# Attention with relative positions and experts on one core: two score banks per maximum, corner blocks as the fixed side, turned maxima one step later

### Which function is being tuned?

```python
q, k, v = proj(Wq, bq), proj(Wk, bk), proj(Wv, bv)       # B=2, H=16, S=2048, HD=16
idx = jnp.clip(pos[None, :] - pos[:, None], -20, 20) + 20
attn1 = jnp.einsum('bhqd,bhkd->bhqk', q, k)
attn2 = jnp.einsum('bhqd,qkd->bhqk', q, rel_k[idx])
attn = jax.nn.softmax((attn1 + attn2) / scale, axis=-1)
w1 = jnp.einsum('bhqk,bhkd->bhqd', attn, v)
w2 = jnp.einsum('bhqk,qkd->bhqd', attn, rel_v[idx])
x = layernorm(x + (w1 + w2) @ Wo.T + bo)
# experts: the same two experts for all tokens of a sequence
h = gelu(x @ W1[e] + b1[e]);  out = sum_e cw[e] * (h @ W2[e] + b2[e])
out = layernorm(layernorm(out + x) * gamma + beta)       # final norms
```

### Which lines change?

The parts are these. Two neighbouring banks of the ring that hold plain first-pass jobs of one chunk are taken by one `tensor_reduce` that gives two maxima (`together`, `take_two`). GpSimd splits the corner blocks as they were loaded, without VectorE's transpose; the split block is then the fixed side (weights) of the corner matmul, with zeros about it, and the one 32-column `pick` is the moving side. The plan moves each "r" job with all jobs behind it to the following steps, spread over up to three of them, and `places_of` puts an "r" that leads a step behind both `second` calls. The counts of `PLAN_B` and `PLAN_A` are changed.

```diff
--- before.py
+++ after.py
@@ -452,9 +452,8 @@
         vs = sb("vs", [P, 2, QT * HG * VW + 2 * (HP - VW)], F32)
         near = sb("near", [P, 2, HG * TPC, WIN], F32)
         side = sb("side", [HP * PARTS, 2, HG * TPC, HP], F32)
-        corner = sb("corner", [HP * PARTS, 2, HG * TPC, HP], F32)
-        cparts = sb("cparts", [HP * PARTS, 2, 2, HG * TPC, HP], BF16)
-        pick = sb("pick", [HP * PARTS, 2, P], BF16)
+        cparts = sb("cparts", [HP * PARTS, 2, HG * TPC, P + HP], BF16)
+        pick = sb("pick", [HP * PARTS, HP], BF16)
         band_rows = sb("band_rows", [P, 2, 3, RW], F32)
         pr = sb("pr", [P, PRB, HG, CH], F32)
         pw = sb("pw", [P, HG, S], F32)
@@ -481,7 +480,7 @@
              "rows_copied", "max_taken_off", "load_held",
              "rel_turned", "rel_added")]
         s_near = [sem(f"near_loaded{i}") for i in range(2)]
-        s_side, s_corner, s_split, s_pick = sem("side_loaded"), sem("corner_turned"), sem("corner_split"), sem("pick_ready")
+        s_side, s_split, s_pick = sem("side_loaded"), sem("corner_split"), sem("pick_ready")
         SIDES = 16 * 2 * PARTS
         s_wrote = [sem(f"rows_written{i}") for i in range(2)]
         block = ctx.enter_context(nc.Block())
@@ -576,14 +575,25 @@
                     k = len(jobs) - 1
                 steps.append([jobs.pop(0) for _ in range(min(k, len(jobs)))])
             assert not jobs, jobs
+            turned = [i for i, mine in enumerate(steps) if any(job[0] == "r" for _, _, job in mine)]
+            if turned:
+
+                i = turned[0]
+                k = [job[0] for _, _, job in steps[i]].index("r")
+                left = steps[i][k:] + [one for mine in steps[i + 1:] for one in mine]
+                steps[i] = steps[i][:k]
+                each = -(-len(left) // min(QT - 1 - i, 3))
+                for j in range(i + 1, QT):
+                    steps[j], left = left[:each], left[each:]
+                assert not left
             return steps
 
-        PLAN_B = plan([4, 4, 5, 5, 6], (0, AT_B + K1, JB[K1:]), (0, AT_C, JC[:EARLY]))
+        PLAN_B = plan([5, 5, 5, 6], (0, AT_B + K1, JB[K1:]), (0, AT_C, JC[:EARLY]))
         PLAN_B0 = plan([6], (0, AT_B + len(JWT), JB0), (0, AT_C, JC[:EARLY]))
         PLAN_C1 = plan([4, 5, 5], (0, AT_C + EARLY, JC[EARLY:LATE]))
         PLAN_C2 = plan([5], (0, AT_C + LATE, JC[LATE:]), (1, AT_A, JA[:AHEAD]))
         PLAN_C2_END = plan([5], (0, AT_C + LATE, JC[LATE:]))
-        PLAN_A = plan([4] * 8 + [5], (1, AT_A + AHEAD, JA[AHEAD:]), (1, AT_B, JB[:K1]))
+        PLAN_A = plan([4] * 3 + [5], (1, AT_A + AHEAD, JA[AHEAD:]), (1, AT_B, JB[:K1]))
         NONE = [[] for _ in range(QT)]
 
         V_CUT = (TPC, NT)
@@ -655,7 +665,7 @@
                 sp.dma_start(near[:, i, :, 0:HP],
                              bass.AP(edge.tensor, edge.offset, [[SIDE, P], [P * SIDE, HG * TPC], [1, HP]])).then_inc(s_near[i], 16)
                 if last or qc:
-                    hold(s_corner, val(go, QC, qc))
+                    hold(s_split, val(go, 4 * QC, 4 * qc))
                 for j in range(PARTS):
                     sp.dma_start(side[HP * j:HP * j + HP, 0, :, :],
                                  bass.AP(edge.tensor, edge.offset, [[SIDE, HP], [P * SIDE, HG * TPC], [1, HP]])).then_inc(s_side, 16)
@@ -841,8 +851,9 @@
                     if TPC * qc <= qt < TPC * (qc + 1):
                         place = P * qt - CH * qc + edge * (P - HP)
                         for h in (2 * pair, 2 * pair + 1):
-                            mm = pe.matmul(st[:, h, place:place + HP], pick[:, edge, :],
-                                           cparts[:, qc % 2, edge, TPC * h + qt - TPC * qc, :],
+                            first = HP * (1 - edge)
+                            mm = pe.matmul(st[:, h, place:place + HP],
+                                           cparts[:, qc % 2, TPC * h + qt - TPC * qc, first:first + P], pick[:, :],
                                            start=False, stop=True, skip_group_check=True)
                 mm.then_inc(s_st, 1)
 
@@ -868,12 +879,10 @@
 
             def places_of(mine):
 
-                kinds = [job[0] for _, _, job in mine]
-                if "r" not in kinds:
-                    return (1, 2, 4)
-                end = kinds.index("r")
-                begin = max([k + 1 for k, (_, _, job) in enumerate(mine) if job in CLOSING and k < end], default=min(1, end))
-                return (begin, max(begin, end - 1), end)
+                if mine and mine[0][2][0] == "r":
+                    return (0, 0, 1)
+                end = [k + 1 for k, (_, _, job) in enumerate(mine) if job in CLOSING]
+                return (end[0], end[0] + 1, end[0] + 2) if end and end[0] < 4 else (1, 2, 4)
 
             def chunk(go, qc, steps):
 
@@ -903,7 +912,7 @@
             for i, job in enumerate(JA):
                 run_job((0, 0), job, NR0 + i)
             pe.wait_ge(s_ones, 5)
-            pe.wait_ge(s_pick, 1 + 2 * PARTS)
+            pe.wait_ge(s_pick, 1 + PARTS)
             chunk((0, 0), 0, PLAN_B0)
             for g in range(B * NG - 1):
                 chunk((0, g), 1, PLAN_C1)
@@ -978,35 +987,34 @@
                     pool.memset(vs[:, kind, place:place + HP - VW], 0.0).then_inc(s_ones, 1)
                     pool.wait_ge(s_ones, 2 + 2 * kind + (first > 0))
                     pool.sem_inc(s_seen, 1)
-            pool.memset(pick[:, :, :], 0.0).then_inc(s_pick, 1)
+            pool.memset(cparts[:, :, :, :], 0.0).then_inc(s_pick, 1)
             pool.wait_ge(s_pick, 1)
             pool.sem_inc(s_seen, 1)
             for j in range(PARTS):
-                for edge, place in ((0, P - HP), (1, 0)):
-                    rows = slice(HP * j, HP * j + HP)
-                    pool.tensor_copy(pick[rows, edge, place:place + HP], t["identb"][rows, rows]).then_inc(s_pick, 1)
-                    pool.wait_ge(s_pick, 2 * j + edge + 2)
-                    pool.sem_inc(s_seen, 1)
+                rows = slice(HP * j, HP * j + HP)
+                pool.tensor_copy(pick[rows, :], t["identb"][rows, rows]).then_inc(s_pick, 1)
+                pool.wait_ge(s_pick, j + 2)
+                pool.sem_inc(s_seen, 1)
             pool.sem_inc(s_pw, 1)
 
             def split_corners(go, qc):
 
                 done = [val(go, 4 * QC, 4 * qc + i + 1) for i in range(4)]
-                parts = cparts[:, qc % 2, :, :, :]
-                pool.wait_ge(s_corner, val(go, QC, qc + 1))
+                parts = cparts[:, qc % 2, :, :].rearrange("p x (n k) -> p n x k", k=HP)[:, 4::-4, :, :]
+                pool.wait_ge(s_side, val(go, SIDES * QC, SIDES * (qc + 1)))
                 pool.sem_inc(s_seen, 1)
-                pool.tensor_copy(parts, corner[:, :, :, :]).then_inc(s_split, 1)
+                pool.tensor_copy(parts, side[:, :, :, :]).then_inc(s_split, 1)
                 pool.wait_ge(s_split, done[0])
                 pool.sem_inc(s_seen, 1)
-                pool.tensor_tensor(corner[0:2 * HP, :, :, :], corner[0:2 * HP, :, :, :], parts[0:2 * HP], ALU.subtract
+                pool.tensor_tensor(side[0:2 * HP, :, :, :], side[0:2 * HP, :, :, :], parts[0:2 * HP], ALU.subtract
                                    ).then_inc(s_split, 1)
                 pool.wait_ge(s_split, done[1])
                 pool.sem_inc(s_seen, 1)
-                pool.tensor_copy(parts[0:2 * HP], corner[0:2 * HP, :, :, :]).then_inc(s_split, 1)
+                pool.tensor_copy(parts[0:2 * HP], side[0:2 * HP, :, :, :]).then_inc(s_split, 1)
                 pool.wait_ge(s_split, done[2])
                 pool.sem_inc(s_seen, 1)
                 rows = slice(HP, 2 * HP)
-                pool.tensor_tensor(parts[rows], corner[rows, :, :, :], parts[rows], ALU.subtract).then_inc(s_split, 1)
+                pool.tensor_tensor(parts[rows], side[rows, :, :, :], parts[rows], ALU.subtract).then_inc(s_split, 1)
                 pool.wait_ge(s_split, done[3])
                 pool.sem_inc(s_seen, 1)
 
@@ -1061,13 +1069,6 @@
 
                 ins.then_inc(s_mc, 1)
                 dve.wait_ge(s_mc, val(go, 4 * QC, number))
-
-            def turn_corners(go, qc):
-
-                dve.wait_ge(s_side, val(go, SIDES * QC, SIDES * (qc + 1)))
-                wait(dve, s_split, val(go, 4 * QC, 4 * qc))
-                dve.transpose(corner[:, :, :, :].rearrange("p e x q -> p (e x q)"),
-                              side[:, :, :, :].rearrange("p e x k -> p (e x k)")).then_inc(s_corner, 1)
 
             def take(go, job, at):
                 kind = job[0]
@@ -1083,7 +1084,6 @@
                     plain, window = row_pieces(kc, qt)
                     place = sum(len(row_pieces(k, qt)[0]) + (row_pieces(k, qt)[1] is not None) for k in range(kc))
                     if job == NEXT[qc]:
-                        turn_corners(go, qc)
                         dve.wait_ge(s_near[qc % 2], val(go, 16 * QC, 32 * (qc // 2 + 1)))
                     for a, e in plain:
```

(27 more changed lines are left out.)

### Where does the old version spend its time?

How to read it: one execution, slowest core, us unless ns; L and a number is a source line. 1 busy time by engine, 2 the same in 40 slices (tenths; PEclk the granted TensorE clock), 3 DMA queues, 4 the chain that set the end, 5 groups by cost and what they waited for, 6 DMA issues and landing times. The chain is left out here.

```text
span 2750.5 us, 45013 instructions
## 1 busy us (share of the span) xinstructions
PE 2414.1 (88%) x16280; PEld 1131.1 (41%) x16280; DVE 1863.2 (68%) x4905; ACT 1316.1 (48%) x1541; POOL 687.7 (25%) x1025
## 2 busy tenths in 40 slices
PE   4837999999899999999999999899999669989998
PEld 2511333433433343343334334333433446656656
DVE  3947887887788888878788877888886243332223
ACT  2511655455456645555564565565456313332222
POOL 1551323232223323222231322223133120000000
PEclk9955999999999999999999999999999879999999
DMA  4983233434423342442334235333422330001000
GB/s 161 283 235 88 64 70 81 85 70 96 96 68 71 83 85 56 106 101 66 69 86 83 56 90 105 77 72 86 82 51 48 76 107 16 8 24 61 8 8 16
DMA packets 459095, 219.64 MB, mean 80 GB/s; under 512 B 246902, under 2 KB 448122, under 8 KB 458874
## 3 DMA queue, kind: packets, MB, share of 16 engines
q1 hardware_dynamic: 367514, 175.71, 27.6%
q10 hardware_dynamic: 91360, 41.05, 5.6%
HBM read 133.22 MB, written 83.02 MB: 79 GB/s over the span
## 5 line engine op out<-in xcount | busy, mean ns | idle before, releaser
L1089 DVE TENSOR_REDUCE mx<-sc_ps 128x1 f32<-128x512 f32 (+5 forms) x2368 | 1255.6, 569 | 302.4 <-PE sc_ps L817 286.2
L954 ACT ACTIVATE pr<-st_ps 128x1024 f32<-128x1024 f32 x1024 | 999.4, 1022 | 781.1 <-PE st_ps L837 512.6
L817 PE MATMUL sc_ps<-ks,qs 96*128 96x512 bf16 (+3 forms) x2432 | 733.4, 364 | 105.9 <-DVE mx L1094 31.1
L837 PE MATMUL st_ps<-qs,ks 99*128 99x512 bf16 (+3 forms) x2304 | 623.4, 353 | 9.1 <-DMA qs<-mt 4.5
L863 PE MATMUL o_ps<-pr,vs 128*32 128x512 f32 (+4 forms) x5120 | 558.4, 527 | 0.5 <-ACT pr L954 0.5
L1029 POOL COPY pw<-pr 32x128 f32<-32x128 f32 (+3 forms) x752 | 230.0, 306 | 1142.9 <-ACT pr L954 1043.0
L817 PEld LDWEIGHTS sc_ps<-ks,qs 96*128 96x128 bf16 x2432 | 199.3, 98 | 623.1 <-DVE mx L1089 258.0
L837 PEld LDWEIGHTS st_ps<-qs,ks 99*128 99x128 bf16 x2304 | 216.0, 100 | 211.6 <-ACT pr L954 82.4
L1478 PE MATMUL hp_ps<-x1t,w1s 128*128 128x512 f32 x512 | 233.2, 609 | 20.7 <-ACT hid L1554 16.5
L1554 ACT ACTIVATE hid<-hp_ps,b1s 128x512 f32<-128x512 f32 x128 | 86.1, 686 | 275.1 <-PE hp_ps L1478 274.9
L1675 DVE SCALAR_TENSOR_TENSOR y<-op_ps,wb,y 128x256 f32<-128x256 f32 x60 | 24.9, 478 | 279.6 <-PE op_ps L1492 279.6
(11 more groups left out here) (154 smaller groups left out, 1697.6 us busy)
## 6 DMA issues: line engine op xcount, KB each, us to landing
near<-skewed_rows SPq DMA_DIRECT2D x32, 1280.0 KB, 7.4
skewed_rows<-band_rows ACTq DMA_DIRECT2D x98, 220.5 KB, 3.1
skewed_rows<-band_rows ACTq DMA_DIRECT2D x117, 147.0 KB, 2.1
k_parts<-parts SPq DMA_DIRECT2D x64, 192.0 KB, 3.4
qs<-q_parts SPq DMA_DIRECT2D x192, 64.0 KB, 2.8
ks<-k_parts SPq DMA_DIRECT2D x144, 64.0 KB, 2.4
ks<-k_parts SPq DMA_DIRECT2D x48, 192.0 KB, 6.1
v_ones<-vst SPq DMA_DIRECT2D x64, 136.0 KB, 2.3
```

The lines of the kernel that those rows point to most:

```text
L817: mm = pe.matmul(bank[:, a - lo:e - lo], qs[0:KR, qc, h, q0:q0 + P], ks[0:KR, kind, h, a:e], start=(i == 0), stop=True, skip_group_check=True)
L837: mm = pe.matmul(st[:, h, a - CH * qc:e - CH * qc], ks[:, kind, h, P * kt:P * kt + P], qs[:, qc, h, a - CH * qc:e - CH * qc], start=(i == ...
L954: act.activation(pr[:, n % PRB, 2 * pair:2 * pair + 2, :], st[:, 2 * pair:2 * pair + 2, :], ACT.Exp).then_inc(s_exp, 1)
L1089: ins = dve.tensor_reduce(mx[:, row, place:place + 1], bank[:, a:e], AX.X, ALU.max)
```

### What were the times without the change?

| | |
|---|---|
| time, median of 3 (lowest to highest) | 2748.67 us (2747.48 to 2751.28) |
| the profiled execution: time, span | 2752.43 us, 2750.5 us |
| PE (TensorE) busy | 2414.1 us, 88% |
| DVE (VectorE) busy | 1863.2 us, 68%, 4905 instructions |
| ACT (ScalarE) busy | 1316.1 us, 48% |
| POOL (GpSimd) busy | 687.7 us, 25% |

### Did it help?

The kernel now needs 5.2% more time.

The changed kernel takes 2890.1 us (median of 4, 2879.6 to 2892.0) against 2748.1 us: ratio 1.0517, 95% interval 1.0477 to 1.0557, so 5.2% slower. In the profiled executions the span grew from 2750.5 to 2877.8 us.

A forecast was written before the change was run, and what follows sets the result against it. It took TensorE (220 of 240 us busy in attention), with VectorE close behind (197), tied by a three-bank ring, as the bound. 40 + 25 - 15 = 50 us gained gave 2699 us; predicted 2700, 8 in 10 within 2655 to 2760.

The forecast's parts named there:

- The price of coupling: Ring of three banks: a pair starts when its second bank is full and frees its first late; 15 us taken back.
- The way to be slower: Pairs hold the first bank 538 ns longer, two fifths on TensorE's path: 86 us lost, 2795 us; slower had chance 0.19.
- The saving of 58 us on VectorE: Full-bank maxima on VectorE: 400 pairs among 1280, each 1222 ns instead of 1368, 58 us less work.
- The 25 us to be recovered from waits on maxima: TensorE in attention: of 45 us of waits on maxima, 25 us recovered through VectorE's 98 us less work.
- waits of the ring: In attention, TensorE's remaining 20 of 240 us are mostly waits from the three-bank ring that ties it to VectorE.
- The 40 us for the turned maxima: TensorE's 45.5 us wait for split maxima, 1.7 us a visit, covered by moving "r" behind second-pass pairs: 40 us gained.
- The transposes' 39.6 us: VectorE loses the 32 corner transposes: 39.6 us of its work, part of 98 us coming off it.

The follow-up runs named there:

- the late start alone: Kernel before, but VectorE waits until both banks of a pair are full, then takes and frees each with its own instruction; 2804.4 us, ratio 1.0197.
- the late freeing alone: Kernel before, but VectorE takes each bank of a pair as soon as it is full and frees both only with the second instruction; 2827.5 us, ratio 1.0273.
- both together: Kernel before, but VectorE waits for both banks of a pair, takes them with two instructions, frees both with the second; 2960.3 us, ratio 1.0763.

### Why was the prediction wrong?

The main cause: VectorE takes two banks of a ring of three together, starting late and freeing late. Added alone to the kernel before, the pairing cost 198 us (2949.7 us, ratio 1.0728). Without it the rest of the change is 38 us faster than before (2714.3 us, ratio 0.9866). The whole change gave 2890.1 us, so within it the pairing cost 176 us, where 2700 us in all had been predicted. The forecast was a sum: 40 us gained on the wait for the turned maxima and 25 on waits for maxima, less 15 for the pairing. Of the 190 us by which it missed, 161 are the price of the pairing, and 27 are gains that came out smaller (38 us instead of 65).

**The price of coupling, put at 15 us, was the step that failed.** The prediction saw both effects, that a pair frees its first bank after 1222 ns instead of 684 and starts only when the second is full, but priced them as a small correction. With the instructions of before, the late start alone cost 52 us (ratio 1.0197), the late freeing alone 76 us (1.0273), and both together 210 us (2960.3 against 2750.1 us, ratio 1.0763), more than their sum. In that last kernel no instruction spans two banks, so the loss lies in the waits and releases and not in the merged instruction. How the two combine is read from the code and from the timeline after, where TensorE waited about 0.5 us for a pair to end and VectorE 0.55 us for the following fill: with three banks and two in hand, TensorE has one bank to fill during a pair, and VectorE has none or one to take when the pair is done. No run with a longer ring tested that the three banks are what makes it costly. The profile before showed that there was little room, though not how much would be lost: in attention VectorE was 82% busy (197 of 240 us) and TensorE 92%, and VectorE already stood idle 286 us before its maxima because TensorE had not filled a bank.

**The way to be slower was named, and its time fell short.** The prediction's strongest rival put 538 ns, by which a pair holds its first bank longer, on TensorE's path in two fifths of 400 pairs and gave 86 us, 2795 us in all. It counted the late freeing only. Over all 394 pairs the measured cost of pairing alone, 198 us, is 503 ns a pair on average. Not all of it is waiting: 61 us of it are longer busy time of TensorE.

**The saving of 58 us on VectorE was mis-sized.** The prediction counted 400 pairs, each 146 ns shorter than two single maxima. The number of pairs was nearly right (394) and so was the time of one (1222 against 1225 ns). What was wrong is the price of two single maxima: 2 x 684 = 1368 ns. The 684 ns are one instruction from start to end, and neighbours overlap. A line of the timeline before, around 1008 us, shows two of them back to back:

```profile
1008.25 1.29 DVE L1089 TENSOR_REDUCE mx<-sc_ps 128x1 f32<-128x512 f32 x2 [0.18 <-PE sc_ps L817]
```

They take 1.29 us, not 1.37, so a pair saves about 0.06 us and 394 pairs 24 us. With the pairing alone VectorE's busy time fell by 20.9 us (1863.2 to 1842.3). The page before held the hint as well: 1280 maxima of 684 ns would be 876 us, and it counts 817.5 us busy. In the changed kernel the busy time of all maxima on full banks was only 5 us less, 812.6 us.

The Trainium skill ("VectorE: DVE Perf Modes", section "The TRN2 errata — SBUF-src ops pay a fixed extra latency per instruction") gives an instruction that reads PSUM 120 cycles plus one for each element at 0.96 GHz, by which one would estimate 658 ns for 512 columns and 1192 for 1024. The trace has 684 and 1225 ns for one instruction by itself, near to it, but as the price of the next in a row of them the measured start-to-start, 0.6 us, decides.

**Idle time went up by more than work went down.** On VectorE, waiting for TensorE before the maxima rose from 286.2 us to 356.8 + 127.4 = 484.2 us, 198 us more, and its work fell by 54.5 us; the difference, 143.5 us, is 16 us more than the span's growth of 127 us, as VectorE's waits elsewhere shrank by that much. Taking work off an engine that is second in line gave nothing here once its hand-overs came later. These waits, before and then after:

```profile
DVE mx L1089 <- PE sc_ps L817: 286.2, 339, 38.9
```

```profile
DVE mx L1143 <- PE sc_ps L827: 356.8, 315, 41.6
...
DVE mx L1089 <- PE sc_ps L827: 127.4, 152, 2.8
```

**The 25 us to be recovered from waits on maxima were lost instead.** TensorE's matmuls waited 63.8 us for maxima before and 159.3 us in the changed kernel, over the whole span. Without the pairing they waited 37.7 us, 26 us less than before, so a gain of the forecast's size was there, and the pairing undid it. The sums are, before, 27.6 + 31.1 + 2.8 + 2.3; changed, 118.0 + 20.6 + 10.4 + 10.3; without the pairing, 20.8 + 12.1 + 2.8 + 2.0. The prediction also took most of the 20 us in 240 that TensorE stood still for waits of the ring, but from 520 to 2200 us its waits for maxima were 49 us of 155 us idle, about as much as the 45.5 us for the turned maxima.

**The 40 us for the turned maxima were twice too large, and the gain came another way.** The prediction had the wait covered by 1.7 us of TensorE work in front of that job. The new plan alone (that job and all behind it moved, the new counts, the new places) gave 21 us (2729.4 us, ratio 0.9928). The wait fell from 53.2 us in 32 visits to 31.9 in 23, not to nothing, and waits for key loads rose from 4.8 to 29.4 us. TensorE's idle time stayed as it was (336.4 and 335.7 us), and its matmuls were busy 23 us less, at a mean granted clock of 0.952 instead of 0.947. Which part of the plan (its counts or the moved jobs) delays the keys, and why the busy time fell, was not tried.

**The transposes' 39.6 us** gave about 15 us, by the difference of the kernel with the new plan alone and the one that also has the new corner blocks (2729.4 and 2714.3 us). Together with the plan they make most of the 38 us by which the change without pairing is faster. That 38 us lie near the predicted total of 50 us is chance: that total had 15 us taken back for a pairing which this kernel does not have.

### What carries over to other kernels?

Before one instruction takes k banks of a ring of n, ask what the producer can do during it (n - k banks) and what is ready when it ends; here, with k = 2 and n = 3, both answers were bad, and a pair cost half a microsecond on average. Other sizes were not run. Price the saving by start-to-start times of neighbours in the timeline, not by the mean duration of one. To price a hand-over, keep the instructions and move only the wait or the release: 52, 76 and 210 us were measured here with no work changed.

### What did the runs show of the hardware?

With the pairing's waits, TensorE's busy time grew too. With the pairing alone the same 16280 matmuls were busy 2475.3 us instead of 2414.1, at a mean granted clock of 0.930 instead of 0.947. Of the 197 us that this span grew, 136 are idle time and 61 are longer busy time. In the changed kernel, against the one without the pairing, it is 137 us of idle time and 29 of busy time (2416.3 against 2387.0 us), at a clock of 0.946 against 0.953. These are single profiled executions, and busy time is modelled. Three stretches of the kernel with the pairing alone (columns: length; busy time of PE, PEld, DVE, ACT, POOL with their counts; granted clock; busy share of the DMA engines; GB/s):

```profile
760.00:800.00 40.00, 36.98 (x393) 16.89 (x392) 29.75 (x78) 19.97 (x22) 8.75 (x13) 1.00 0.34 75
800.00:840.00 40.00, 30.67 (x240) 13.36 (x237) 26.27 (x39) 16.80 (x20) 7.00 (x12) 0.96 0.45 86
840.00:880.00 40.00, 34.73 (x218) 12.78 (x219) 29.50 (x98) 18.38 (x21) 13.56 (x17) 0.83 0.14 37
```

TensorE is busy 37 of 40 us at the full clock, then only 30.7, and in and behind that gap the clock granted falls to 0.96 and 0.83, a mix of the levels 2.4 and 1.2 GHz. The kernel before has such falls too, but fewer: from 760 to 1000 and from 1000 to 1240 us it was granted 0.99 and 0.98, and this kernel 0.95 in both. How much of the 61 us the clock accounts for was not isolated.

VectorE's tiny casts were long where GpSimd worked. Two lines of the timeline before, near 548 us:

```profile
548.24 2.12 POOL L1009 TENSOR_TENSOR cparts<-corner,cparts 32x1024 bf16<-32x1024 f32 x1 [0.18 <-POOL cparts L1005]
...
548.34 2.05 DVE L1135 CAST mparts<-mrest 128x16 bf16<-128x16 f32 x1
```

A cast of 16 elements a partition took 2.05 us, and ended 0.03 us after GpSimd's subtraction. All 32 casts of this line fit: 8 ran with no GpSimd instruction beside them and took 0.17 or 0.18 us, and 24 started 0.1 to 0.2 us after a GpSimd instruction that splits corner blocks, took 0.90 to 2.05 us, and ended 0.02 to 0.03 us after it. It is one link of the chain that TensorE waited for with the turned maxima. The Trainium skill ("SBUF — State Buffer", section "SBUF: two separate sides") says that VectorE and GpSimd share a port pair under an exclusive lock that the first to start keeps for its whole instruction; for a VectorE instruction with one input this holds where it runs in a mode that uses two ports, which by the Trainium skill a cast can enter. By that rule the cast waits for the subtraction to end, and the trace agrees, by these ends. No run here took the GpSimd work away from beside the casts, and none shows the mode they ran in.
